# Edge sums of a graph network: one scattering-and-adding loop, or a plain scatter into source order with a second pass

## The edit

The loop no longer joins equal sources. VectorE finds for each edge the tile of 128 source nodes it belongs to (`hot`, 25 tiles), counts edges of each tile along the free axis with a scan, and two small matmuls with bf16 matrices count over partitions; together with a running count (`run`) that gives each edge a row of its own in a DRAM array `edge_rows`, sorted by source tile. GpSimd scatters rows there without adding and waits only once a quad, and rows are 144 words wide: 128 sums, the node's number within its tile, and zeros. Records and places have three buffers, and bodies of the loops hold six batches. A new stage, `tile_sums`, reads `edge_rows` in 220 runs of 512 rows through five buffers, builds four one-hot matrices a run, multiplies them with the rows on TensorE and adds the result to the tile's sums in SBUF. `node_update` takes the sums from there. Tables for the runs are made at the end of the attention stage, and the last 512 rows of each tile are cleared while the message layers run; the clearing of the four arrays goes.

```diff
@@ -36,8 +36,14 @@
 MW = 7
 RW = MW + D
 TW = D + 2
-SPARE = NP
-NACC = 4
+UNIT = 4 * P
+Q2 = (EP + NT * (UNIT - 1)) // UNIT
+HR = 144
+JUNK = Q2 * UNIT
+RECS = 3
+EB = 6
+LAP = 20
+LOADS = 5
 BIG = float(2.0 ** 100)
 SLOPE = 0.2
...
+            dve.wait_ge(total_ready, 1)
+            step(v.memset(none[:], 0.0))
+            step(v.memset(tile_of[:], 0.0))
+            step(v.tensor_scalar(total[:], total_ps[:, 0:NT], float(UNIT - 1), None, ALU.add))
+            step(v.tensor_copy(units_i[:], total[:]))
+            step(v.tensor_single_scalar(units_i[:], units_i[:], 9, ALU.arith_shift_right))
+            step(v.tensor_copy(units[:], units_i[:]))
+            step(v.tensor_tensor_scan(unit_end[:], units[:], none[:], 0.0, ALU.add, ALU.add))
+            step(v.tensor_tensor(k.row_base[:], unit_end[:], units[:], ALU.subtract))
+            step(v.tensor_scalar(k.row_base[:], k.row_base[:], float(UNIT), -1.0, ALU.mult, ALU.add))
+            step(v.tensor_scalar(total[:], unit_end[:], -1.0, 0.0, ALU.add, ALU.max))
+            step(v.tensor_scalar(total[:], total[:], float(UNIT), None, ALU.mult))
+            step(v.tensor_copy(k.last_row[:], total[0:1, :]))
+            for t in range(NT):
+                step(v.scalar_tensor_tensor(tile_of[:], k.iota_wide[:, 0:Q2], unit_end[:, t:t + 1], tile_of[:], ALU.is_ge,
+                                            ALU.add))
+            step(v.tensor_copy(k.quad_tile[:], tile_of[0:1, :]))
+            step(v.tensor_scalar(tile_of[:], k.iota_wide[:, 0:Q2], float(UNIT), total[:, NT - 1:NT], ALU.mult, ALU.min))
+            step(v.tensor_copy(k.quad_row[:], tile_of[0:1, :]))
             for i, (a, b) in enumerate(halves):
...
+
+        @block.gpsimd
+        def _(pool):
+            _, at = nc.values_load_multi_w_load_instructions(
+                k.last_row[0:1, 0:NT], engines=[mybir.EngineType.Pool], min_val=0, max_val=JUNK - UNIT,
+                skip_runtime_bounds_check_because="the last rows of a tile")
+            clear = k.zero_b[:].bitcast(F32)[:, 0:192].unsqueeze(1).to_broadcast([P, 3, 192])
+            for t in range(NT):
+                pool.dma_start(k.edge_rows[bass.ds(at[t], UNIT), :].rearrange("(p r) f -> p (r f)", p=P)
+                               .rearrange("p (a b) -> p a b", b=192), clear).then_inc(rows_cleared, 16)
+            pool.wait_ge(rows_cleared, 16 * NT)
...
         sp.dma_start(k.el_rec[:, s, u, :], k.attr[bass.ds(offs[u], P), :]).then_inc(k.el_loaded[s], 16)
-        sp.dma_start(k.el_pair[:, s, u, :], k.meta[bass.ds(offs[u], P), 2:4]).then_inc(k.el_loaded[s], 16)
+        sp.dma_start(k.el_pair[:, s, u, :], k.meta[bass.ds(offs[u], P), 2:7]).then_inc(k.el_loaded[s], 16)
...
         def _(sp):
-            with sp.Fori(1, IT) as it:
-                for s in range(2):
-                    sp.wait_ge(ends_ready, it * 2 + (s - 1))
-                    sp.wait_ge(ea_ready, it * 4 + (2 * s - 2))
-                    load_records(nc, k, sp, it * (2 * B) + s * B, s)
+            def body(it, first, last):
+                for o in range(EB):
+                    if first and o < RECS:
+                        continue
+                    sp.wait_ge(ends_ready, it * EB + (o + 1 - RECS))
+                    sp.sem_inc(passed, 1)
+                    sp.wait_ge(ea_ready, quads(it, o + 1 - RECS, 0))
+                    sp.sem_inc(passed, 1)
+                    load_records(nc, k, sp, it * (EB * B) + o * B, o % RECS)
+
+            laps(sp, body)
         @block.gpsimd
         def _(pool):
-            def body(it, first):
-                for j in range(4):
-                    pool.wait_ge(rows_ready, it * 4 + (j + 1))
+            def body(it, first, last):
+                for o in range(EB):
+                    pool.wait_ge(idx_ready, it * EB + (o + 1))
                     pool.sem_inc(passed, 1)
-                    for a in range(NACC):
-                        if not (first and j == 0):
-
-                            pool.wait_ge(added[a], it * 64 + 16 * j)
-                            pool.sem_inc(passed, 1)
-                        pool.indirect_dma_start(k.sums_flat[a], bass.IndirectOffsetOnAxis(idx[:, j, a:a + 1], 0),
-                                                rows[:, j, a, :], None, compute_op=ALU.add).then_inc(added[a], 16)
-            body(0, True)
-            with pool.Fori(1, IT) as it:
-                body(it, False)
-            for a in range(NACC):
-                pool.wait_ge(added[a], 16 * Q)
+                    for h in range(2):
+                        j = (2 * o + h) % 4
+                        pool.wait_ge(rows_ready, it * (4 * EB) + (4 * o + 2 * h + 2))
+                        pool.sem_inc(passed, 1)
+                        for u in range(4):
+                            pool.indirect_dma_start(k.edge_rows,
+                                                    bass.IndirectOffsetOnAxis(idx[:, o % RECS, 4 * h + u:4 * h + u + 1], 0),
+                                                    rows[:, j, u, :], None).then_inc(scattered[j], 16)
+
+            nc.gpsimd.memset(rows[:], 0.0).then_inc(rows_clear, 1)
+            nc.gpsimd.tensor_copy(before_by[:], k.below[:]).then_inc(constants, 1)
+            nc.gpsimd.tensor_copy(all_by[:], k.ones_f[:]).then_inc(constants, 1)
+            laps(pool, body)
+            for j in range(4):
+                pool.wait_ge(scattered[j], 32 * NB3)
...
+            def ranks(it, o, start):
+
+                m, s = it * EB + o, o % 2
+                pe.wait_ge(own_ready, m + 1)
+                if start:
+                    pe.wait_ge(constants, 2)
+                else:
+                    pe.wait_ge(first_ready, m * 2)
+                pe.matmul(rank_ps[:, 0, :], before_by[:], own[:, s], start=True, stop=True)
+                pe.matmul(rank_ps[:, 1, :], all_by[:], own[:, s], start=True, stop=True).then_inc(rank_ready, 1)
...
+                now = tiles_of(it, 0)
+                if first:
+                    turn_ends(0, 0, True)
+                    ranks(0, 0, True)
+                    turn_features(0, 0, 0, True)
+                    turn_features(0, 0, 1, True)
+                    product1(0, 0, 0, now, True)
+                for o in range(EB):
+                    more = not (last and o == EB - 1)
+                    start = first and o == 0
+                    if more:
+                        turn_ends(it, o + 1, False)
+                        ranks(it, o + 1, False)
+                        turn_features(it, o + 1, 0, False)
+                    product1(it, o, 1, now, False)
+                    product2(it, o, 0, start)
+                    if more:
+                        turn_features(it, o + 1, 1, False)
+                        now = tiles_of(it, o + 1)
+                        product1(it, o + 1, 0, now, False)
+                    product2(it, o, 1, start)
+
+            laps(pe, body)
...
+            def relu2(it, o, h, start):
+                q, j = quads(it, o, h), (2 * o + h) % 4
+                act.wait_ge(low_ready, it * EB + (o + 1))
+                if not start:
+                    act.wait_ge(*spent(it, o - 2, h))
+                a.copy(rows[:, j, :, H:H + 1], src_low[:, o % RECS, 4 * h:4 * h + 4].unsqueeze(2)).then_inc(rows_ready, 1)
                 act.wait_ge(h2_ready, q + 1)
-                act.wait_ge(join_ready, n1)
-                if not first:
-                    act.wait_ge(sum_ready, q - 1)
-                for u in range(4):
-
-                    m = a.activation(h2[:, j % 2, u, :], h2_ps[:, u * P:(u + 1) * P], ACT.Relu,
-                                     scale=valid[:, s, 4 * h + u:4 * h + u + 1])
-                m.then_inc(h2_done, 1)
+                a.activation(rows[:, j, :, 0:H], h2_ps[:, h, :].rearrange("p (u h) -> p u h", h=H), ACT.Relu
+                             ).then_inc(rows_ready, 1)
...
+            def ends_of(it, o, start):
+
+                m, s, r = it * EB + o, o % 2, o % RECS
+                dve.wait_ge(rec_loaded[r], it * (32 * B * EB // RECS) + (32 * B * (o // RECS) + 32 * B))
+                v.tensor_copy(ends[:, s], pair[:, r]).then_inc(ends_ready, 1)
                 dve.wait_ge(ends_ready, m + 1)
-                ch.step(v.tensor_tensor(near[:, s], ends[:, s, :, 1], k.tile_base[:, bass.ds(m * B, B)], ALU.subtract))
-                if not first:
+                ch.step(v.tensor_tensor(near[:, s], ends[:, s, :, 1], k.tile_base[:, bass.ds(it * (EB * B) + o * B, B)], ALU.subtract))
+                ch(v.tensor_scalar(low[:, s], near[:, s], 0.0, None, ALU.is_ge))
+                if not start:
                     dve.wait_ge(miss_t_ready, m - 1)
                 v.tensor_tensor(miss[:, s], near[:, s].unsqueeze(2).to_broadcast([P, B, P]),
                                 k.iota_row[:].unsqueeze(1).to_broadcast([P, B, P]), ALU.not_equal).then_inc(miss_ready, 1)
-
-            def joins_of(m, s, first):
-
-
-                dve.wait_ge(src_t_ready, m + 1)
```

(234 more changed lines are left out.)

227 lines of the change are left out of this document (91 added, 136 removed).

## What the kernel has to compute

```python
row, col = (edge_index[0], edge_index[1])          # row = src (unsorted), col = dst (sorted)
h = jnp.concatenate([x[col], edge_attr], axis=1)
h = jax.nn.relu(h @ W1.T + b1)
h = jax.nn.relu(h @ W2.T + b2)
summed = jax.ops.segment_sum(h, row, num_segments=n)
cnt = jax.ops.segment_sum(jnp.ones((h.shape[0],), dtype=h.dtype), row, num_segments=n)
agg = summed / jnp.maximum(cnt, 1.0)[:, None]
z = jnp.concatenate([x, agg, u[batch]], axis=1)
z = jax.nn.relu(z @ Wa.T + ba)
return z @ Wb.T + bb
```

## Where the time went without the edit

| what | value |
|---|---|
| measured, median of 3 runs | 3757.89 us (3755.57 to 3764.54) |
| profiled execution | 3747.33 us, span 3745.6 us |
| PE / PEld busy over the span | 75% / 54% |
| DVE / ACT busy over the span | 60% / 39% |
| POOL busy over the span | 62% |
| first and last scatter of the edge loop (start) | 2164.5 us and 3680.8 us |
| DMA share and rate inside the edge loop, 2400 to 2800 us | 0.52, 53 GB/s |

### Its profile

How to read it: one execution, slowest core, us unless ns; L and a number is a source line. 1 busy time by engine, 2 the same in 40 slices (tenths; PEclk the granted TensorE clock), 3 DMA queues, 4 the chain that set the end, 5 groups by cost and what they waited for, 6 DMA issues and landing times. The chain is left out here.

```text
span 3745.6 us, 75554 instructions
## 1 busy us (share of the span) xinstructions
PE 2814.9 (75%) x16134; PEld 2004.1 (54%) x16135; DVE 2246.0 (60%) x8073; ACT 1460.8 (39%) x3352; POOL 2326.3 (62%) x1835
## 2 busy tenths in 40 slices
PE   7267777777777775557699898887787787887773
PEld 4146656556556564433344476665665666666551
DVE  7289999999999997653422454344344444434433
ACT  2055555555555554330000143333333333333331
POOL 0267777777777775500000078888888888888882
PEclk7565566666666665568799798888989889898986
DMA  4444444444444447947134055555555555555544
GB/s 136 99 112 124 130 116 122 128 121 131 118 120 135 117 112 75 113 131 217 55 106 127 21 55 54 53 53 55 53 53 54 53 52 55 54 53 54 54 45 92
DMA packets 659307, 337.61 MB, mean 90 GB/s; under 512 B 434560, under 2 KB 622771, under 8 KB 658228
## 3 DMA queue, kind: packets, MB, share of 16 engines
q0 software_dynamic: 148736, 86.57, 24.0%
q1 hardware_dynamic: 445046, 110.07, 14.4%
q10 hardware_dynamic: 65248, 138.05, 9.8%
HBM read 156.36 MB, written 202.84 MB: 96 GB/s over the span
## 5 line engine op out<-in xcount | busy, mean ns | idle before, releaser
L2170 POOL DMA_INDIRECT sums<-el_rows,el_idx x816 | 1269.2, 1555 | 616.6 <-DVE el_rows L2384 368.0
L817 POOL DMA_INDIRECT at_hs<-table,at_rec_s x976 | 1049.4, 1075 | 400.7 <-issue 233.0
L855 ACT CAST at_count_s<-near_ps 128x400 f16<-128x400 f32 x976 | 482.9, 495 | 743.1 <-PE near_ps L958 654.4
L958 PE MATMUL near_ps<-at_pair_hot,at_src_low_hot 128*128 128x425 f16 x976 | 472.5, 484 | 328.0 <-ACT at_count_s L855 268.1
L2382 DVE CAST el_idx<-el_place 128x4 uint32<-128x4 f32 x204 | 35.3, 173 | 835.5 <-DMA sums<-el_rows,el_idx 795.3
L930 PEld LDWEIGHTS sums_ps<-at_hw,at_hit 128*128 128x128 f32 x1952 | 469.0, 331 | 34.1 <-issue 29.1
L930 PE MATMUL sums_ps<-at_hw,at_hit 128*128 128x66 f32 x1952 | 440.8, 407 | 8.9 <-DVE acc L1004 8.9
L958 PEld LDWEIGHTS near_ps<-at_pair_hot,at_src_low_hot 128*128 128x128 f16 x976 | 137.2, 141 | 434.8 <-ACT at_count_s L855 341.4
L2318 ACT ACTIVATE el_h<-el_h_ps,el_valid 128x128 f32<-128x128 f32 x816 | 232.5, 368 | 248.0 <-PE el_h_ps L2232 246.3
L996 DVE TENSOR_SCALAR at_pair_hot<-iota_wide,at_rec_s 128x400 f16<-128x400 f16 x976 | 322.3, 332 | 0.1
L1004 DVE SCALAR_TENSOR_TENSOR acc<-acc,at_fade,sums_ps 128x66 f32 x976 | 266.5, 273 | 64.8 <-PE sums_ps L930 57.6
(11 more groups left out here) (369 smaller groups left out, 4902.7 us busy)
## 6 DMA issues: line engine op xcount, KB each, us to landing
slots<-at_count_s ACTq DMA_DIRECT2D x122, 850.0 KB
el_rec<-attr SPq DMA_DIRECT2D x816, 32.0 KB
chunk<-slots SPq DMA_DIRECT2D x256, 100.0 KB
chunk<-slots ACTq DMA_DIRECT2D x208, 100.0 KB
attr<-in_edge_attr SPq DMA_DIRECT2D x16, 1248.0 KB
at_rec_s<-meta SPq DMA_DIRECT2D x976, 3.5 KB
at_hs<-table,at_rec_s POOLq DMA_INDIRECT x976
el_pair<-meta SPq DMA_DIRECT2D x816, 1.0 KB
```

The lines of the kernel that those rows point to most:

```text
L817: pool.indirect_dma_start(hs[:, s, u, :], None, k.table, bass.IndirectOffsetOnAxis(rec[:, s, u, 0:1].bitcast(U32), 0)).then_inc(gathered[s ...
L855: a.copy(count[:, (n.o + d) % 2, i, 0:AW], near[:, (n.o + d) % 2, 0:AW]).then_inc(count_ready, 1)
L958: pe.matmul(near[:, s, 0:SW], low_hot[:, s, i, :], pair_hot[:, s, i, :], start=False, stop=True, skip_group_check=(i > 0)).then_inc(near_r ...
L2170: pool.indirect_dma_start(k.sums_flat[a], bass.IndirectOffsetOnAxis(idx[:, j, a:a + 1], 0), rows[:, j, a, :], None, compute_op=ALU.add).th ...
```

## Measured

The kernel now needs 4.4% less time.

The kernel after takes 3590.13 us (median, 3586.66 to 3605.92) beside 3757.44 us of the kernel before: a ratio of 0.956, with an interval of 0.9528 to 0.9591. Its profiled execution has a span of 3585.0 us. The forecast was 3570 us.

What follows compares the result with a forecast made beforehand. The prediction took GpSimd's scatters to bound the edge loop, with TensorE next after the change. It summed 3758 - 476 (loop) + 286 (second pass) = 3568 us, and predicted 3570 us, range 3430 to 3720 us.

Steps and rivals of the forecast that it cites:

- The plain scatter priced by one gather of the attention loop: Edge loop, GpSimd: a scatter without addition was taken to cost what that gather costs, 0.94 us with 0.30 us ahead.
- The strongest way to slower that was named: Edge loop: plain scatter still costs 1.55 us, loop saves under 200 us, second pass takes 300 us; about 3850 us; slower 0.11.
- 9.9 us or less, since three of four waits go too: Edge loop, GpSimd: a batch of eight plain scatters needs at most 9.9 us in place of 14.9 us.
- TensorE as the next bound: Edge loop: TensorE's 11.8 us per batch lose 3.9 us, so about 8 us stay, with some waits on top.
- The 10.2 us a batch that I took: Edge loop: 10.2 us per batch, 1040 us for the loop, 476 us less than before.
- The second pass at 1.3 us a run and 286 us: Second pass, 220 runs: VectorE's compare, an addition from PSUM, register loads and waits; memory may set it instead.
- Tables and clearing +15 us, end stage -15 us: Outside loop and second pass: tables and clearing add about 15 us; end stage saves about 15 us of loads and additions.

## Review

### Why the prediction was right, and where it was not

The main cause of the outcome is the price of the addition in memory on GpSimd. An indirect scatter of 128 rows takes GpSimd 1.555 us with the addition and 1.034 us without it, plus 0.30 us ahead of each in both kernels; 816 scatters one behind the other are 1516 us and 1091 us. With the addition alone taken out of the kernel before, the scatter took 1.006 us, its loop 1073 us and the kernel 3319.75 us (its sums are then lost). With the addition put back alone into the kernel after (with all rows cleared ahead), the scatter took 1.554 us, the loop 1515 us and the kernel 4076 us. The second pass, which makes the sums again, costs 273 us of the 425 us that the loop saves.

- **The plain scatter priced by one gather of the attention loop, 0.94 and 0.30 us: right for a scatter that nothing disturbs.** The median plain scatter takes 0.969 us, the mean one 1.034 us. The price was one row; the mean of all gathers stands on the page before, 1.075 us, and with it a batch comes to 11.0 us beside the measured 10.7 us:

```profile
L817 POOL DMA_INDIRECT at_hs<-table,at_rec_s x976 | 1049.4, 1075 | 400.7 <-issue 233.0
```

- **The strongest way to slower that was named, a plain scatter that still costs 1.55 us, at about 3850 us: it did not come, and was priced too low.** With the addition put back into the kernel after, the scatter cost 1.554 us and the loop saved 2 us, not something under 200 us; that kernel took 4076 us in a single run, 66 us of it from a later start of the loop.
- **"9.9 us or less, since three of four waits go too": wrong.** The 0.30 us ahead of a scatter stay where nothing is waited for, so eight scatters take 8 x 1.27 = 10.2 us at least, and 10.7 us as measured.
- **TensorE as the next bound, with 8 us of work in a batch: wrong.** GpSimd stayed the bound. TensorE was busy for 350.75 of 400 us, 9.4 us of a batch at a granted clock of 0.87, and waited for the rest. In the kernel before with the addition taken out, TensorE did all its old work, joins too, in 10.5 us a batch, at a granted clock of 1.00; its 11.8 busy us of before were partly time at a lower clock (0.89). What it needs cannot be read from busy time at a mixed clock. The 10.2 us a batch that I took came close to the measured 10.7 us for the wrong reason, which is luck.
- **The missing 0.5 us of a batch are VectorE's.** While VectorE compares 128x1024 elements in 1.22 us, a scatter that GpSimd starts takes 1.49 us in the mean of 38, in place of 0.97 us. With that comparison cut to 128x128 the mean scatter fell to 0.976 us and the loop to 1044 us, 10.2 us a batch. The Trainium skill, SBUF — State Buffer, section "Who interferes with whom", says that a VectorE instruction with two SBUF inputs contends with a GpSimd instruction that reads SBUF; the comparison has two such inputs. The trace agrees in that the scatter is held back; that the scatter's issue reads SBUF, and that this port is what holds it, no run here shows.
- **The second pass at 1.3 us a run and 286 us: near in size, wrong in its bound.** It took 1.17 us a run (256.5 us from the first matmul to the last) and 273 us with the start of the stage. I built the sum from VectorE's work and left memory as a doubt; the loads set the pace, since half of the matmuls taken away moved nothing (3598 us beside 3590 us, and the intervals of the two ratios overlap; 257.9 beside 256.5 us for the pass) and VectorE waited for loads.
- **Tables and clearing +15 us, end stage -15 us: measured +9 and -17 us.** The +9 us is no measure of the tables: the loop started at 2164.5 and 2180.4 us in two profiled executions with the stages of the kernel before ahead of it, and at 2170.7 to 2195.9 us in five with those of the kernel after.
- **The buffers were not priced at all, and the gain hangs on them too.** With records, places and node numbers in two buffers in place of three the kernel took 3842.09 us, about 2% slower than the kernel before; with the places alone in two it took 3723.86 us, 0.7% faster than it. That was a way to slower that the forecast did not name; the three buffers of the change kept it off. The count should come from the rows: a place can be written anew only when its scatter has landed, and VectorE, which waits for that, also makes the masks that TensorE starts from.

So the forecast of 3570 us beside 3590 us rests on two near prices (the undisturbed scatter's and the second pass's, 286 us beside 273 us), on a loop that was forecast to save 476 us and saved 425 us, and on two bounds that were named wrongly.

### What to carry to other kernels

An indirect DMA that adds is priced apart from one that writes: read GpSimd's duration of each from the trace, and compare what the addition costs with what a second pass over the written rows costs. When the pacing engine becomes faster, count the buffers between it and the engines that feed it again: here two buffers in place of three cost 251 us of the loop, though the scatter cost the same. And before an engine is named as the next bound, look at the clock under its busy time.

### What the runs showed of the hardware

- The addition multiplies packets. Queue rows over the whole run (packets, MB, share) of the kernel before, of the kernel before with the addition taken out, and of the kernel after:

```profile
q0 software_dynamic: 148736, 86.57, 24.0%
```

```profile
q0 software_dynamic: 57344, 86.57, 14.5%
```

```profile
q0 software_dynamic: 59344, 100.63, 13.9%
```

  With the same bytes the queue has 91392 packets fewer without the addition, 112 for each of the 816 scatters. The first two counts come out as 32 packets for each gather and each plain scatter, and 144 for each adding one. In the kernel after, the 25 clearings are in the row besides.
- The granted clock of TensorE differs between these loops, and its busy time does not tell which way. From 2400 to 2800 us it was 1.00 in the kernel before without the addition (busy for 400.00 of 400 us), 0.89 in the kernel before (318.90 us), 0.87 in the kernel after (350.75 us), 0.78 with the places in two buffers (332.13 us) and 0.68 with all three in two (354.10 us). Busy time grows as the clock falls: one product of 64x512, two instructions, took 2.07 us with two buffers while the clock was 0.50 of full speed (1.2 GHz), and 1.12 us while it was 1.00 (2.4 GHz). The two rows of the timeline, and the clock in their two stretches (behind the five busy times):

```profile
2605.67 2.07 PE L2295 MATMUL el_h_ps<-el_ea_t,w1b 64*128 64x512 f32 x2
...
2621.46 1.12 PE L2295 MATMUL el_h_ps<-el_ea_t,w1b 64*128 64x512 f32 x2
```

```profile
2605.67:2607.74 2.07, 2.07 (x4) 0.57 (x4) 1.30 (x5) 0.58 (x1) 1.10 (x2) 0.50 0.03 8
2621.46:2622.58 1.12, 1.12 (x5) 0.36 (x5) 0.29 (x3) 0.68 (x2) 0.17 (x1) 1.00 0.00 0
```

- A scatter that adds is hardly held back by VectorE's comparison. In the kernel after with the addition put back, the 21 scatters from 2400 to 2800 us that start while a comparison runs take 1.58 us in the mean beside 1.55 us, where plain ones take 1.49 beside 0.97 us. Why is open.
- The issues of SyncE take time of their own: the 16 record loads of a batch start 0.52 to 0.53 us apart in the kernel after, as before, about 8.4 us of the 10.7 us. It was not tried which of SyncE and TensorE would set the pace behind GpSimd.
